# Attention block: maxima five steps ahead of the scores instead of six, and their transpositions placed later

### Which function is being tuned?

```python
mod = (_silu(L0_c) @ L0_wmod).reshape(8, 6, 1, -1)
h = _layernorm(x) * (1 + ca) + sa
q, k = concat(content, rope) per head;  v = content
scores = jnp.einsum('bqhd,bkhd->bhqk', q, k) / np.sqrt(2 * HEAD_DIM)
attn = softmax(scores);  out = einsum('bhqk,bkhd->bqhd', attn, v) @ w_out
x = x + ga * out
h = _layernorm(x) * (1 + cb) + sb
x = x + gb * (fwht(silu(h @ W1.T) * (h @ W3.T)) @ W2.T)
```

### What was edited?

LEAD goes from 6 to 5: step s computes the max tiles of step s + 5. The opening pass thus has max tiles in its steps 11 to 15 in place of 10 to 15, and the closing pass in its steps 0 to 10 in place of 0 to 9. The four transpositions of maxima (maxT0 to maxT3) move to later places, by one step in the opening and closing passes and by three or more tiles in the steady ones, and ScalarE's negations of them move with them.

```diff
--- before.py
+++ after.py
@@ -47,7 +47,7 @@
     J = 4
     NG = HEADS // J
     STEPS = NG * TT
-    LEAD = 6
+    LEAD = 5
     PART = 2 * HD
     CONTENT_AT = 3 * HD
     MROW = CONTENT_AT + 3 * HD
@@ -199,17 +199,17 @@
             (0, ahead(5), "in0", "open"), (1, ahead(5), "in1", "open"), (3, ahead(5), "kvrope", "nxt"),
             (4, ahead(5), "q0", "nxt"), (5, ahead(5), "k0", "nxt"), (7, ahead(5), "v0", "nxt"), (8, ahead(5), "q1", "nxt"),
             (9, ahead(5), "k1", "nxt"), (13, ahead(5), "v1", "nxt"), (13, ahead(8), "hT0", "ln"),
-            (14, ahead(0), "hT1", "ln"), (14, ahead(5), "maxT0", "nxt"),
+            (14, ahead(0), "hT1", "ln"), (15, ahead(0), "maxT0", "nxt"),
         ]
         STEADY = [
-            (1, ahead(6), "q0", "nxt"), (3, ahead(0), "maxT1", "cur"), (3, ahead(7), "kvrope", "nxt"), (5, ahead(5), "k0", "nxt"),
-            (6, ahead(7), "maxT2", "cur"), (7, ahead(4), "q1", "nxt"), (8, ahead(4), "k1", "nxt"), (8, ahead(6), "hT0", "ln"),
-            (9, ahead(5), "out0", "prev"), (10, ahead(6), "maxT3", "cur"), (11, ahead(3), "hT1", "ln"), (12, ahead(1), "v0", "nxt"),
-            (13, ahead(7), "v1", "nxt"), (14, ahead(6), "maxT0", "nxt"), (15, ahead(7), "out1", "prev"),
+            (1, ahead(6), "q0", "nxt"), (3, ahead(3), "maxT1", "cur"), (3, ahead(7), "kvrope", "nxt"), (5, ahead(5), "k0", "nxt"),
+            (7, ahead(2), "maxT2", "cur"), (7, ahead(4), "q1", "nxt"), (8, ahead(4), "k1", "nxt"), (8, ahead(6), "hT0", "ln"),
+            (9, ahead(5), "out0", "prev"), (11, ahead(2), "maxT3", "cur"), (11, ahead(3), "hT1", "ln"), (12, ahead(1), "v0", "nxt"),
+            (13, ahead(7), "v1", "nxt"), (15, ahead(2), "maxT0", "nxt"), (15, ahead(7), "out1", "prev"),
         ]
         CLOSING = [
-            (2, ahead(5), "maxT1", "cur"), (6, ahead(5), "maxT2", "cur"), (7, ahead(5), "fw0", "ffn"),
-            (8, ahead(5), "fw1", "ffn"), (9, ahead(5), "fw2", "ffn"), (10, ahead(5), "maxT3", "cur"),
+            (3, ahead(5), "maxT1", "cur"), (7, ahead(5), "maxT2", "cur"), (7, ahead(5), "fw0", "ffn"),
+            (8, ahead(5), "fw1", "ffn"), (9, ahead(5), "fw2", "ffn"), (11, ahead(5), "maxT3", "cur"),
             (11, ahead(5), "out0", "prev"), (12, ahead(5), "out1", "prev"), (13, ahead(5), "fw3", "ffn"),
         ]
 
@@ -326,10 +326,10 @@
             (4, 2): ("kv_lo",), (6, 3): ("k0",), (7, 3): ("q1",), (8, 2): ("k1",), (10, 0): ("out0",),
             (10, 3): ("invert0",), (14, 3): ("stats2",), (15, 2): ("stats0",), (15, 3): ("out1",)}
         SCALAR_AT = {
-            (0, 0): ("h_hi1",), (0, 2): ("sums3",), (2, 1): ("q0",), (3, 0): ("maxT1", "attn_hi0",), (4, 0): ("kvrope",),
-            (5, 2): ("sums0",), (6, 1): ("k0", "attn_hi1",), (6, 3): ("maxT2",), (7, 2): ("q1",), (8, 0): ("k1",),
-            (8, 3): ("hT0",), (9, 1): ("sums1",), (10, 3): ("maxT3",), (11, 1): ("hT1",), (12, 1): ("v0",),
-            (12, 3): ("sums2",), (13, 3): ("v1",), (14, 0): ("maxT0",), (15, 0): ("h_hi0",)}
+            (0, 0): ("h_hi1",), (0, 2): ("sums3",), (2, 1): ("q0",), (3, 0): ("attn_hi0",), (3, 1): ("maxT1",), (4, 0): ("kvrope",),
+            (5, 2): ("sums0",), (6, 1): ("k0", "attn_hi1",), (7, 1): ("maxT2",), (7, 2): ("q1",), (8, 0): ("k1",),
+            (8, 3): ("hT0",), (9, 1): ("sums1",), (11, 1): ("maxT3", "hT1",), (12, 1): ("v0",),
+            (12, 3): ("sums2",), (13, 3): ("v1",), (15, 0): ("h_hi0",), (15, 1): ("maxT0",)}
         STATS_FIRST = {(7, 0): 0, (7, 2): 1, (8, 0): 2, (8, 2): 3}
         AGGREGATE_FIRST = (8, 3)
         SINGLE_FROM = 10
```

### What does the profiler show before the change?

The page is one execution under the profiler, slowest core; times in us unless marked ns, Lnnn a source line. Parts: engine busy times, 40 slices in busy tenths (PEclk is TensorE's granted clock), DMA queues, the critical chain, the costliest instruction groups (busy, mean ns, idle before and its releaser), DMA issues.

```text
span 783.5 us, 12411 instructions
## 1 busy us (share of the span) xinstructions
PE 766.5 (98%) x4260; PEld 539.2 (69%) x4260; DVE 516.1 (66%) x925; ACT 446.0 (57%) x853; POOL 391.3 (50%) x303
## 2 busy tenths in 40 slices
PE   7999999999999999999999999999999999999997
PEld 4655556656666656656656554588889898988987
DVE  5798788888887897888787774763343435334242
ACT  2277778777777877877777776741323424142330
POOL 3765686485484584675666514364142322424111
PEclk9999999999999999999999999999999999999999
DMA  6602423323324223223323260001010100101010
GB/s 192 188 16 85 112 70 100 96 69 117 80 74 129 62 83 121 69 76 95 83 66 116 56 214 25 23 21 34 2 33 0 33 31 3 33 0 33 0 33 28
DMA packets 44976, 52.99 MB, mean 68 GB/s; under 512 B 14328, under 2 KB 26424, under 8 KB 44928
## 3 DMA queue, kind: packets, MB, share of 16 engines
q1 hardware_dynamic: 43648, 51.75, 22.6%
q10 hardware_dynamic: 1280, 0.62, 0.4%
HBM read 16.39 MB, written 4.47 MB: 27 GB/s over the span
## 4 chain that ended last, share of the span: by engine, by line
PE 90%; DVE 3%; ACT 2%; DMA 2%; POOL 1%; issue 1%; SPq 1%; POOLq 0%; ACTq 0%; DVEq 0%
PE ps L528 29%; PE ps L639 15%; PE ps L554 15%; PE ps L647 15%; PE ps L726 12%; PE ps L534 2%; DVE maxima L1059 1%; ACT probs_ab L826 1%; DMA wmod_sb<-wmod 1%; DMA stack<-neg_max 1%; PE ps L678 1%; DMA stack<-parts 1%; PE ps L573 0%; SPq L355 0%; PE ps L592 0%
## 5 line engine op out<-in xcount | busy, mean ns | idle before, releaser
L1059 DVE TENSOR_REDUCE maxima<-ps 128x1 f32<-128x512 f32 x512 | 320.4, 682 | 73.7 <-PE ps L639 72.9
L826 ACT ACTIVATE probs_ab<-ps 128x512 f32<-128x512 f32 x344 | 187.0, 606 | 54.6 <-PE ps L647 51.4
L639 PE MATMUL ps<-stack 96*128 96x512 f32 x512 | 213.9, 418 | 2.8 <-DMA stack<-parts 1.9
L647 PE MATMUL ps<-stack 97*128 97x512 f32 x512 | 207.9, 410 | 2.1 <-ACT probs_ab L826 1.1
L639 PEld LDWEIGHTS ps<-stack 96*128 96x128 f32 x512 | 97.3, 190 | 71.0 <-DVE maxima L1059 39.0
L1203 POOL CAST stack<-rope_rows 48x4096 fp32r<-48x4096 f32 (+1 forms) x32 | 113.1, 3547 | 56.4 <-DMA rope_rows<-r_hi 32.2
L884 ACT ACTIVATE silu_sb<-ps 128x512 f32<-128x512 f32 x64 | 38.2, 597 | 162.9 <-PE ps L528 162.9
L647 PEld LDWEIGHTS ps<-stack 97*128 97x128 f32 x512 | 96.6, 190 | 47.6 <-ACT probs_ab L826 15.6
L826 ACT ACTIVATE probs_c<-ps 128x512 f32<-128x512 f32 x168 | 92.8, 605 | 25.8 <-PE ps L647 23.7
L1125 DVE TENSOR_TENSOR hid<-ps,silu_sb 128x512 f32<-128x512 f32 x64 | 44.2, 691 | 94.9 <-PE ps L528 90.1
L1180 POOL TENSOR_TENSOR h_lo<-h_raw,h_hi 128x512 fp32r<-128x512 f32 x30 | 38.3, 1288 | 120.6 <-ACT h_hi L746 120.6
(11 more groups left out here) (126 smaller groups left out, 1082.8 us busy)
## 6 DMA issues: line engine op xcount, KB each, us to landing
stack<-parts SPq DMA_DIRECT2D x190, 128.0 KB, 2.9
x<-x_in SPq DMA_DIRECT2D x8, 512.0 KB, 4.1
attn<-pv_sb SPq DMA_DIRECT2D x32, 128.0 KB
inv<-inv_dram SPq DMA_DIRECT2D x16, 256.0 KB
out<-x SPq DMA_DIRECT2D x7, 512.0 KB, 3.1
gate_now<-gates_dram SPq DMA_DIRECT2D x16, 128.0 KB, 3.7
wmod_sb<-wmod SPq DMA_DIRECT2D x1, 1024.0 KB, 10.3
w_raw<-w2t SPq DMA_DIRECT2D x1, 1024.0 KB, 5.8
```

The lines of the kernel that those rows point to most:

```text
L639: nc.tensor.matmul(ps[:, MAXB + bank_turn(n, at), :], stack[mg][0:MROW, 0, j, qt * P:(qt + 1) * P], stack[mg][0:MROW, 1, j, :], start=True ...
L647: nc.tensor.matmul(ps[:, SCB + bank_turn(k.b, at), :], stack[g][0:MROW + 1, 1, j, kt * P:(kt + 1) * P], stack[g][0:MROW + 1, 0, j, :], sta ...
L826: nc.scalar.activation(probs_of(k.b, s)[:, j, :], ps[:, SCB + bank_turn(k.b, J * s + j), :], ACT.Exp, scale=SCALE).then_inc(exp_done, 1)
L1059: nc.vector.tensor_reduce(out=maxima[mg % 2][:, TT * j + qt:TT * j + qt + 1], in_=ps[:, MAXB + bank_turn(n, at), :], axis=AX.X, op=ALU.max ...
```

### What were the times without the change?

| what | value |
|---|---|
| time, median of 3 | 786.22 us |
| the profiled execution's own time | 785.39 us |
| its span | 783.5 us |
| PE busy | 766.5 us (98%) |
| DVE busy | 516.1 us (66%) |
| ACT busy | 446.0 us (57%) |
| POOL busy | 391.3 us (50%) |
| chain that ended last: PE / DVE / ACT / DMA | 90% / 3% / 2% / 2% |
| line 639, max tiles on PE: 512 matmuls | 213.9 us, mean 418 ns |
| line 1059, maxima on DVE: 512 reductions | 320.4 us, mean 682 ns |

### What was expected?

TensorE was taken to bound the steady passes, VectorE the opening pass. Opening saving -1.5, steady waits +5 and closing DMA +1 gave +4.5 us, so 790.7 us, between 784.2 and 797.0 us.

### Did it help?

Run time went up by 4.2%.

The changed kernel takes 820.23 us (median of 4 runs, 813.67 to 822.65); the kernel before, timed with it, 785.69 us (784.78 to 786.62). The ratio is 1.042, with a 95% interval of 1.039 to 1.045: the change costs 34.5 us.

A forecast was written before the change was run, and what follows sets the result against it.

The forecast's parts named there:

- the waits for the shared bank: Steady passes: TensorE should wait for the PSUM bank about 0.5 us at hT1 behind maxT3, 0.3 us at q1 behind maxT2.
- should just land in time in the steady passes: Steady passes: the DMA of negated maxima, with 2.6 to 3 us between transposition and first score, costs no wait.
- the waits for reductions: Steady passes, three of four groups: the transposition waits for its group's last max tile to be reduced, 0.1 to 0.4 us each.
- the give-back: Steady passes: VectorE catches up, later max tiles wait less; some 1.5 us of waits become 0.7 us net, times 7 passes, 5 us.
- The opening's saving: Opening pass: four max tiles fewer save 2.4 us; 0.9 us returns in the closing pass, a net gain of 1.5 us.
- The closing pass: Closing pass: group 2's DMA, issued a step later with weights under way, may cost 1 to 3 us more; counted as 1.

### Why was the prediction wrong?

It forecast the direction, slower, but 4.5 us where 34.5 us were measured, and its range ended at 797 us. The direction was not luck, since the waits for the shared bank that it named are there, but its largest term was put at nothing.

The main cause is that the DMA which carries the negated maxima lands after the first score tile of its group is due. With the score tiles freed of that row and of the wait for it the changed kernel took 798.4 us in place of 820.2, and the same edit moved the kernel before by only 2.4 us; so about 20 of the 34.5 us are this wait and what follows from it. The rest is put down to TensorE waiting for ScalarE to read the shared bank behind each transposition; that is read from the traces, and no run took these waits away alone.

- The step that failed: "should just land in time in the steady passes". This was said of the DMA of the negated maxima, with 2.6 to 3 us between the transposition and the first score tile, and no time was given for the landing. The room was even a little larger in group 1, 3.4 us before TensorE had to wait, but transposition, negation and DMA together took 4.2 to 5.3 us there: issue 1.27 us after the transposition (0.97 before), and a landing of 2.9 to 4.0 us where it had been 1.8 us, because the later place put the DMA behind a 256 KB broadcast that it used to precede. With a landing of 1.8 us it would have been in time. (Once in the steady passes the room itself was too small: 1.9 us for group 0 at the end of the first of them, where no projection fills it yet, and TensorE waited 1.10 us.) With that one transposition put back three tiles the DMA landed in 1.8 us in every steady pass and the kernel took 809.5 us, 10.7 us less. The landings of the kernel before could not show this; the question to ask was what other DMA is issued in the slot that this one moves into.
- The wait for the shared bank, until ScalarE has read the transposition, was named and undersized. It was forecast at 0.5 us behind the transposition of group 3 and 0.3 us behind that of group 2, and the weight loads there waited 0.49 and 0.38 us; but those behind group 1 (0.50 us) and group 0 (0.20 us) were left out. Together with the waits for reductions it was counted at 1.5 us in a pass, 0.7 us net. With the row and the DMA waits taken out, a steady pass took 58.87 us from one transposition of group 0 to the next, against 56.88 us in the kernel before with the same taken out: 2.0 us. So the give-back that was set against it, VectorE catching up, is not to be seen in the pass. The weight loads of max tiles did wait less for VectorE, 35.1 us in place of 38.9 in the whole run, but before the change PE was busy for 98% of the span, and there was little slack for this to fill.
- The waits for the last reductions exist (22 of them, 4.6 us on PE), as forecast, but taking them away gained nothing. With six steps of lead and the late transpositions they are gone, and the time was 820.5 us, the same; the waits for the negation took their place (17.8 us on weight loads against 11.7).
- The opening's saving, 2.4 us on VectorE and 1.5 us net of the four tiles that the closing pass gets back, is not to be seen in the times: the two leads, with the transpositions at the same places, took 820.2 and 820.5 us. In the traces the first score tile starts 15.1 us after the first max tile in place of 15.9, so 0.8 us was saved, less than forecast, as the first transposition now waits 1.04 us for its last reduction and that score tile 0.61 us for its own row of maxima.
- The closing pass was forecast at 1 us. There PE waited 0.50, 1.69 and 2.98 us for the rows of groups 0, 1 and 2, against 0.41 us before, and the pass, from its first score tile to that of its last group, took 50.8 us in place of 42.1. The term was seen and undersized: group 1, where the DMA took only 1.8 us, was not counted at all, though the closing pass has no projections between transposition and score tile to cover it.
- Not foreseen: behind three of the longer waits the granted clock fell, which lengthened the work there. The one run of the changed kernel in which the mean clock stayed at 0.998 took 813.7 us, the three at 0.986 to 0.988 took 820.2 to 822.7 us, so by this comparison 6.5 to 9 us of the loss go with the lower clock. This is an estimate, and these us are among the 20 above, since with the row and its waits left out the mean clock was back at 0.993 to 0.998.

### What carries over to other kernels?

A small DMA that others wait for need not have one fixed landing time; here 8 KB took 1.8 to 5.0 us in one kernel. Before moving its issue, list what else is issued in the microsecond ahead of its new place, and take the landing time from an instance that stands behind such a transfer. When a chain of transposition, evacuation and DMA is moved by a step, count the slack of each use of it apart, in the pass with the least work in between too, and not by the median. In a kernel whose TensorE is 98% busy do not count on a wait of a few tenths in each group being absorbed: here it came to 2.0 us in a pass. And where two waits stand in series on one engine, look what the second does when the first is gone; here it grew by what the first had lost.

### What did the runs show of the hardware that had not been expected?

After some waits of TensorE the granted clock fell. In the changed kernel PE stood still for 1.92 us ahead of the score tile at 302.06 us, and was busy for 2.13 us of the 4 us before it. The stretches around it (window, its length, busy us and instructions of PE, PEld, DVE, ACT and POOL, then granted clock, DMA share and GB/s):

```profile
298.00:302.00 4.00, 2.13 (x8) 1.43 (x8) 3.00 (x5) 2.15 (x4) 1.90 (x2) 1.00 0.26 72
302.00:303.40 1.40, 1.33 (x4) 0.68 (x4) 0.56 (x1) 0.79 (x2) 1.28 (x1) 0.79 0.00 0
303.40:306.70 3.30, 3.30 (x18) 0.63 (x17) 1.51 (x3) 0.34 (x1) 3.21 (x3) 0.57 0.01 2
306.70:310.00 3.30, 3.30 (x18) 2.72 (x15) 2.56 (x5) 2.79 (x6) 0.53 (x1) 1.00 0.00 0
```

and the block of 16 matmuls of probabilities and values that fell into the slow stretch, behind one at the full clock in the same pass (two rows, 293.82 to 295.74 us, 1.92 us):

```profile
293.82 1.06 PE L554 MATMUL ps<-probs_ab,v_ones 128*32 128x512 f32 x8
...
294.70 1.04 PE L554 MATMUL ps<-probs_c,v_ones 128*32 128x512 f32 x8
...
303.47 3.27 PE L554 MATMUL ps<-probs_ab,v_ones 128*32 128x512 f32 x16
```

The clock goes from 2.4 GHz (1.00) mostly to 1.2 GHz (a mean of 0.57 over 3.3 us), and the 16 matmuls take 3.27 us in place of 1.92: 1.35 us more, behind one wait. The Trainium skill, "TensorE: Matmul & The Clock Gate", Part 1, calls the lower rate the default state that activity releases; the trace agrees in that the fall comes right behind idle time. It did not follow each wait. Two more such stretches stand in this trace, behind the waits of 1.57 us (up to 179.15 us) and 2.98 us (up to 501.33 us):

```profile
179.90:183.40 3.50, 3.50 (x18) 0.61 (x17) 2.07 (x3) 0.88 (x2) 3.34 (x3) 0.51 0.00 0
500.80:507.60 6.80, 6.27 (x18) 2.42 (x22) 1.39 (x2) 1.79 (x3) 0.00 (x0) 0.50 0.00 0
```

while behind the waits of 1.51 us (425.39 us) and 1.69 us (484.32 us) the clock stayed at 1.00. What decides between them no run here shows. The scatter between runs goes with it: of the four runs of the changed kernel the three at a mean clock of 0.986 to 0.988 took 820.2 to 822.7 us, and the one at 0.998 took 813.7 us. With the row and its waits left out of the changed kernel, the mean clock was 0.993 to 0.998, about that of the kernel before (0.993 to 0.997).
